# Every second pair of expert weights loaded from ScalarE's DMA queue

## The edit

SyncE keeps the loads of slots 0 and 2 of each later round. ScalarE issues those of slots 1 and 3, from its own queue, in the stream of its expert work: slot 3 of the round after it has issued the silu of the round's second expert (r = 1), slot 1 of the next round after that of the sixth (r = 5). Each load waits for the same `eo_filled` count as before. The first round's four loads stay with SyncE.

```diff
@@ SyncE @@
             with sp.Fori(1, E // R) as i:
-                for q in range(Q):
+                for q in range(0, Q, 2):
 
                     sp.wait_ge(eo_filled[0], i * R + (2 * q + 2 - R))
                     load_pair(i, q)
@@ ScalarE @@
+            def load_pair(i, q):
+                nc.scalar.dma_start(w_pair[q], experts_w[bass.ds(i * Q + q, 1)].rearrange("o p n -> p (o n)")).then_inc(w_loaded[q][0], 16)
+
@@ ScalarE, experts(i) @@
                     nc.scalar.activation(silu_e[0:H3, r % 2], gu_bank[r % 2][0:H3, 0:3 * P], ACT.Silu).then_inc(silu_done[0], 1)
+                    if r == 1 and type(i) is not int or r == 1 and i > 0:
+                        act.wait_ge(eo_filled[0], i * R)
+                        load_pair(i, 3)
+                    if r == 5 and (type(i) is not int or i < E // R - 1):
+                        act.wait_ge(eo_filled[0], i * R + 4)
+                        load_pair(i + 1, 1)
```

## The computation

```python
E, K, CAP, H, I = 64, 6, 128, 512, 192
def _moe(x, gate_w, gate_up_proj, down_proj, ...):
    ...
    topk_w, topk_idx = jax.lax.top_k(scores, K)
    ...                                    # buf_tok, buf_w: (E, CAP) tokens and weights of each expert
    gx = xp[buf_tok]
    gu = jnp.einsum('ech,ehi->eci', gx, gate_up_proj)
    g, u = jnp.split(gu, 2, axis=-1)
    hid = jax.nn.silu(g) * u
    eo = jnp.einsum('eci,eih->ech', hid, down_proj) * buf_w[..., None]
    routed = jnp.zeros((T + 1, h), x.dtype).at[buf_tok.reshape(-1)].add(eo.reshape(-1, h))[:T]
    ...
```

## The kernel as it stood

| what | value |
|---|---|
| time, median of 3 (lowest to highest) | 931.53 us (930.85 to 933.08) |
| profiled execution: time, span | 930.52 us, 928.7 us |
| PE, DVE, ACT, POOL busy | 89%, 42%, 27%, 28% of the span |
| mean granted TensorE clock | 0.982 |
| DMA moved | 136.78 MB, mean 147 GB/s |

### One profiled run, no edit

The page is one execution under the profiler, slowest core; times in us unless marked ns, Lnnn a source line. Parts: engine busy times, 40 slices in busy tenths (PEclk is TensorE's granted clock), DMA queues, the critical chain, the costliest instruction groups (busy, mean ns, idle before and its releaser), DMA issues.

```text
span 928.7 us, 15410 instructions
## 1 busy us (share of the span) xinstructions
PE 826.6 (89%) x6176; PEld 581.5 (63%) x6176; DVE 391.5 (42%) x877; ACT 253.0 (27%) x462; POOL 256.5 (28%) x221
## 2 busy tenths in 40 slices
PE   5898999989898898999999997989898998899892
PEld 4675665666666665664644565767676766677761
DVE  2465462745637365452557632322222222222234
ACT  2345252442524335233312011212121121122110
POOL 2201212120021211100003423444454454454440
PEclk9999999999999999999999998999999999999997
DMA  9560000000000000210005148999999999999858
GB/s 345 214 237 3 12 2 1 13 1 13 2 1 13 1 13 1 85 36 1 12 1 195 66 164 290 291 306 310 322 277 301 288 283 301 292 301 302 238 75 282
DMA packets 33526, 136.78 MB, mean 147 GB/s; under 512 B 5172, under 2 KB 6708, under 8 KB 29376
## 3 DMA queue, kind: packets, MB, share of 16 engines
q1 hardware_dynamic: 19280, 106.94, 31.4%
q0 software_dynamic: 14192, 29.08, 15.2%
HBM read 114.53 MB, written 25.69 MB: 151 GB/s over the span
## 4 chain that ended last, share of the span: by engine, by line
PE 42%; DMA 27%; issue 14%; DVE 10%; POOL 3%; ACT 3%; SPq 0%; POOLq 0%; DVEq 0%; ACTq 0%
DMA sums<-arena 22%; PE job_bank L932 7%; PE job_bank L967 4%; DMA arena<-x3n_rows,arena 4%; PE job_bank L903 3%; PE job_bank L908 3%; PE job_bank L975 2%; PE s_all L1104 2%; PE job_bank L926 2%; PE job_bank L1010 2%; PE job_bank L1034 2%; PE s_all L1059 2%; DVE mx L675 2%; DVE arena L672 2%; POOL sums L495 1%
## 5 line engine op out<-in xcount | busy, mean ns | idle before, releaser
L1104 PE MATMUL s_all<-arena 128*128 128x128 f32 x1536 | 186.6, 279 | 0.4 <-ACT arena L596 0.4
L1104 PEld LDWEIGHTS s_all<-arena 128*128 128x128 f32 x1536 | 181.3, 196 | 1.1 <-issue 1.1
L495 POOL DMA_INDIRECT sums<-arena x63 | 99.9, 1586 | 170.2 <-DVE arena L827 137.0
L457 POOL TENSOR_TENSOR arena<-arena,rden 128x512 f32<-128x512 f32 (+1 forms) x40 | 38.3, 957 | 375.7 <-DVE rden L681 375.7
L817 DVE TENSOR_TENSOR arena<-arena,s_all 64x256 f32<-64x256 f32 x64 | 22.8, 356 | 220.7 <-ACT arena L606 220.7
L526 ACT COPY arena<-job_bank 128x512 f32<-128x512 f32 (+3 forms) x146 | 72.5, 505 | 119.0 <-PE job_bank L903 27.6
L596 ACT COPY arena<-job_bank 128x512 f32<-128x512 f32 x64 | 37.4, 586 | 177.4 <-PE job_bank L1091 177.4
L635 DVE COPY arena<-job_bank 128x384 f32<-128x384 f32 (+4 forms) x120 | 67.2, 566 | 37.3 <-PE job_bank L1034 22.2
L486 POOL DMA_INDIRECT arena<-x3n_rows,arena x64 | 67.3, 1051 | 43.8 <-issue 36.2
L1091 PEld LDWEIGHTS job_bank<-cst,arena 128*128 128x128 f32 x256 | 29.8, 142 | 76.6 <-DMA arena<-x3n_rows,arena 49.0
L1091 PE MATMUL job_bank<-cst,arena 128*128 128x128 f32 x256 | 40.3, 281 | 35.8 <-DMA arena<-x3n_rows,arena 34.0
(11 more groups left out here) (126 smaller groups left out, 1061.4 us busy)
## 6 DMA issues: line engine op xcount, KB each, us to landing
arena<-experts_w SPq DMA_DIRECT2D x32, 2304.0 KB, 10.6
arena<-mw SPq DMA_DIRECT2D x5, 960.0 KB, 15.6
arena<-woT SPq DMA_DIRECT2D x1, 2560.0 KB, 11.1
sums<-arena SPq DMA_DIRECT2D x10, 256.0 KB, 10.0
x3n_rows<-arena SPq DMA_DIRECT2D x9, 256.0 KB, 2.0
sums<-x_all SPq DMA_DIRECT2D x2, 1024.0 KB, 10.7
arena<-sums SPq DMA_DIRECT2D x2, 1024.0 KB, 6.2
x_all<-sums SPq DMA_DIRECT2D x8, 256.0 KB, 5.7
```

What stands on the lines that cost most here:

```text
L495: nc.gpsimd.indirect_dma_start(sums[e % 2], bass.IndirectOffsetOnAxis(row_of[:, e:e + 1], 0), eo[:, e % G], None, compute_op=ALU.add).then ...
L1104: last = mm(gu_bank[r % 2][:, m * P:(m + 1) * P], w[:, k, m], gxT[:, r % 2, k * P:(k + 1) * P], start=k == 0, stop=k == KD - 1)
```

## Timing with the edit

The edit cost 6.0% of the run time.

The changed kernel takes 986.89 us (median of 4 runs, 983.13 to 1002.56) against 931.19 us before: a ratio of 1.0599, 95% interval 1.0525 to 1.0673. The run of 1002.56 us was in a slower state of the chip, at a granted clock of 0.949, and is left out of the ratio. The profiled execution took 986.24 us, its span is 983.7 us (928.7 before), and TensorE's mean granted clock fell from 0.982 to 0.963.

A forecast was written before the change was run, and what follows sets the result against it. The prediction took the DMA engines to bound the kernel in the expert loop. Slower and faster gathers were to cancel but for a loss of 2 to 3 us, giving 933 us, 8 times in 10 between 923 and 944.

The forecast's parts named there:

- ScalarE's added issues: On ScalarE, 14 load issues are added; it idles 140.8 us before the silu alone, so they cost nothing that counts.
- the DMA engines hold the loop: In the expert loop the DMA engines, busy 0.99 to 1.00 at about 300 GB/s, hold the kernel, not load issue.
- the lateness is covered: Half the loads start about 4 us later; some 22 us from issue to first use cover a 10.6 us landing.
- slower gathers beside two loads and faster ones beside none cancel: In the expert loop, gathers slow for 4 to 6 us in 22 and speed up for 2 to 4; these cancel.
- bunch as foreseen: In the expert loop, pair loads that followed each other at 11 us would come at 15 and 7 us.
- a faster kernel: Overlapping loads fill dead time at load starts; a quarter of 34.0 us gather waiting gone gives 923 us; chance 0.28.
- slower: The whole kernel takes over 0.3% longer than before; chance 0.35.
- the small loss: DMA engines find too little to do in the expert loop: 0.1 us a pair over 28 pairs, 2 to 3 us.

## Review

### Why the prediction was wrong

The forecast was 933 us, within 0.3% of before; the kernel took 986.89 us, 6.0% longer.

**The main cause** is the moment at which ScalarE issues its loads: some 3.3 us after the slot is free, a load starts just behind a gather of token rows and keeps it from landing in time, and since only half of the loads are late, they also come in twos. With all loads left on SyncE's queue and only that moment put in, the kernel took 985.2 us; with ScalarE's queue kept and its loads issued as soon as the slot was free, it took 927.42 us, a ratio to before of 0.9987 (0.9955 to 1.0019). Within what these runs can tell the queue is worth nothing here, and the moment all of it.

**That ScalarE's added issues cost it nothing:** right. An issue took 0.34 us in an engine that idles for 159.6 us ahead of its silu alone.

**That the DMA engines hold the loop:** right only in part. They were busy 0.99 to 1.00 of it before. But with the same bytes, and each gather issued one addition sooner, the kernel before took 906.29 us in place of 930.82 measured beside it, and from 600 to 850 us its engines moved 312 GB/s in place of 298. So a share of 0.99 was not yet the limit; the time at which the gathers were asked for held the loop too.

**That the lateness is covered, as about four experts lie between a load and its first use:** right for the weights, for which TensorE never waited in the changed kernel either, and beside the point. What has little in hand is the gather. The one issued at 710.07 us of the changed kernel's trace was wanted when TensorE finished the down product before it, at 716.56, 6.5 us later. On empty engines a gather landed in 3.9 us; 0.14 us ahead of a load it took 9.8 us, and TensorE stood for 3.32 us. Before the change the load came 1.9 us after the gather, which landed in 7.8 us, and the wait was under 1 us. That the place counts and not the lateness was shown by holding every load back longer, by a whole expert or about 4.8 us, so that it stood to the gathers as before: 925.44 us. With every load held back by 3.3 us, evenly, it was 961.76 us.

**That slower gathers beside two loads and faster ones beside none cancel, but for 0.1 us a pair:** this is the step that failed. The measured loss is 55.7 us over the 28 pair loads after the first round, 2.0 us a pair. The loads did bunch as foreseen, 18.9 and 6.5 us apart in the stretch of the trace read here, but the two sides are not alike. In the empty stretch a gather lands in 4 us, but TensorE cannot turn that into time: it does one expert in 4.84 us, the engines fall to a share of 0.40 to 0.51, and what they don't carry then is not made up. In the other stretch one gather needs 9.8 us and the next 14.1, and TensorE stands for 3.32 and for 2.53 us. Holding back SyncE's loads as well, so that the late loads came evenly, took the time from 986.89 to 961.76 us. So about 25 us of the loss go with loads that come in twos, and about 34 us stay with late loads evenly spaced, of which every second one still started within 0.34 us behind a gather.

**The clock was missing from the sum.** After a wait of 3.09 us the granted clock was 0.50, 1.2 GHz in place of 2.4, and a gate and up product took 5.25 us in place of 2.84. Over the whole kernel these products took 205.6 us in place of 186.6. The 19.0 us, with 37.9 us more of waiting for gathers (71.9 for 34.0), make 56.9 us; the span grew by 55.0 us. With the late loads evenly spaced the clock was the larger part: 16.6 us more of these products and 13.0 us more of waiting, in a span 29.2 us longer.

**The other side was sought in the wrong place:** a faster kernel was named, by loads that fill each other's start, while slower had a chance of 0.35 and no mechanism beyond the small loss. Slower had the better ground in the rows: the 34.0 us of waiting showed that gathers were already landing at the edge of what TensorE could bear, so what held them longer could go straight into the time.

Issuing the gathers sooner tests the cause from the other end. With each gather issued one addition sooner, the changed kernel took 925.17 us and the kernel before 906.29: the change then costs 18.9 us in place of 55.7. The sooner gathers also put most of ScalarE's loads 2.9 to 5.4 us behind a gather in place of 0.13 to 0.25, so this shows that the loss goes with the gathers, and not how much of it the time in hand and the place are worth each. That the 18.9 us left are late gathers too was read from the traces and not shown by a run of its own.

### What to carry to other kernels

Before a bulk load is moved, on an engine's stream or in time, look in the timeline for the small transfers that start near it: here their 6.5 us in hand, and not the four experts of the load, decided. Do not count on an uneven spacing of equal loads to cancel: here TensorE already ran at its own pace, 4.84 us an expert, in the stretches without a load and could not use them. Where a transfer is waited for longer, price the clock behind the wait as well: here it was 19.0 of 56.9 us. When a change moves work to another queue, ask at what moment it is issued there: here a place ahead of one copy or behind one silu was worth 6%.

### What was not expected of the hardware

A load does not share the engines evenly with gathers and additions. In 6.5 us of a load, its queue had 114 packets and 2.10 MB, 18 KB each, and the indirect queue 131 packets and 0.30 MB, 2.3 KB each: about as many packets, but 87.3% of the engines' time against 16.8%. The Trainium skill, "DMA: Bandwidth & Descriptors", section "Queues, rings and completion order", has each engine take turns between its queues by whole packets; these two rows agree. The turns are not one for one throughout: in the changed kernel, from 719 to 726 us with a load in flight, its queue had 119 packets (73.5%) and the indirect queue 247 (31.5%). Turns of such unequal packets would explain why one load in flight takes a gather from 4 to about 10 us; no run isolated that, and smaller packets of weights were not tried.

A second queue brought nothing: 927.42 us against 927.9. The Trainium skill, "DMA: Bandwidth & Descriptors", section "Issuing engines are not separate DMA queues", says that issuing from several engines saves only issue time, and this run agrees.

Holding every load back by a whole expert was not slower but a little faster, a ratio of 0.9918 (0.9887 to 0.9949). Why is open.
